# Router weights stored first, weight loads behind the first gathers, eight row buffers with gathers six blocks ahead, down bias added one stage later

**Profiler page.** One profiled execution on the slowest core, in us unless ns is written; L12 is line 12 of the kernel. 1 busy time (PEld: TensorE's weight loads), 2 busy tenths in 40 slices (PEclk: granted clock), 3 DMA queues, 4 the chain that ended last, 5 costly groups with the idle time before them and its releaser, 6 DMA issues. The chain is left out here.

```text
span 1627.7 us, 30594 instructions
## 1 busy us (share of the span) xinstructions
PE 1472.1 (90%) x10597; PEld 1308.0 (80%) x10597; DVE 917.1 (56%) x1788; ACT 673.3 (41%) x1393; POOL 638.9 (39%) x483
## 2 busy tenths in 40 slices
PE   5899999998799999999549998989997899999987
PEld 4799998997789999999538887878884788777776
DVE  5544454441888886433656765666774322367635
ACT  3356555564666664333123333333332211133354
POOL 3444455443876664000215544445543200122223
PEclk9899999998899999999569999999996899999978
DMA  6233344337444441000553454443335000021001
GB/s 220 71 119 110 130 143 143 132 119 255 152 174 173 173 159 40 2 1 21 182 206 51 124 127 125 122 124 57 53 51 155 29 1 1 15 71 33 2 7 46
DMA packets 99908, 159.52 MB, mean 98 GB/s; under 512 B 20722, under 2 KB 70435, under 8 KB 98735
## 3 DMA queue, kind: packets, MB, share of 16 engines
q1 hardware_dynamic: 86126, 138.65, 24.7%
q0 software_dynamic: 13632, 18.91, 7.2%
HBM read 116.40 MB, written 41.13 MB: 97 GB/s over the span
## 5 line engine op out<-in xcount | busy, mean ns | idle before, releaser
L1325 POOL DMA_INDIRECT m_sums<-x_y,m_ids x71 | 116.9, 1647 | 183.7 <-DMA m_sums<-x_y,m_ids 97.6
L928 DVE TENSOR_TENSOR hl<-hf,hh 128x256 fp32r<-128x256 f32 x152 | 126.8, 834 | 0.2 <-ACT hh L897 0.2
L962 DVE TENSOR_TENSOR hf<-bank,ge 128x256 f32<-128x256 f32 x152 | 64.0, 421 | 104.7 <-ACT ge L904 103.0
L739 PE MATMUL bank<-ring,x_hi 128*128 x284 | 118.3, 416 | 4.1 <-DVE x_lo L1519 4.1
L904 ACT ACTIVATE ge<-bank 128x256 f32<-128x256 f32 x152 | 58.4, 384 | 151.9 <-PE bank L741 151.7
L1468 ACT ACTIVATE x_hi<-bank 128x256 fp32r<-128x256 f32 x71 | 27.3, 385 | 220.1 <-PE bank L1407 220.1
L394 POOL TENSOR_TENSOR e_lo<-e_raw,e_hi 128x512 fp32r<-128x512 f32 x48 | 60.5, 1285 | 145.4 <-ACT e_hi L614 145.4
L740 PE MATMUL bank<-ring,x_hi 128*128 x284 | 112.3, 395 | 0.0
L741 PE MATMUL bank<-ring,x_lo 128*128 x284 | 112.1, 395 | 0.0
L372 POOL TENSOR_TENSOR qk<-rc,rs 128x512 f32<-128x512 f32 x64 | 81.3, 1280 | 69.1 <-DVE rs L679 67.9
L739 PE MATMUL bank<-xgh,w0h 128*128 128x256 f32 x304 | 87.7, 289 | 19.5 <-DVE xgl L975 12.1
(11 more groups left out here) (386 smaller groups left out, 4509.7 us busy)
## 6 DMA issues: line engine op xcount, KB each, us to landing
ring<-m_split SPq DMA_DIRECT2D x8, 3072.0 KB, 10.8
m_split<-e_hi SPq DMA_DIRECT2D x48, 256.0 KB, 3.4
m_split<-e_lo SPq DMA_DIRECT2D x48, 256.0 KB, 3.7
w0s<-in_c_Wi SPq DMA_DIRECT2D x11, 1024.0 KB, 7.2
w1s<-in_c_Wi SPq DMA_DIRECT2D x11, 1024.0 KB, 6.7
w2s<-in_c_Wo SPq DMA_DIRECT2D x11, 1024.0 KB, 5.7
wsub<-in_c_wT SPq DMA_DIRECT2D x32, 256.0 KB, 3.3
e_raw<-in_m_guT SPq DMA_DIRECT2D x32, 256.0 KB, 4.2
```

What stands on the lines that cost most here:

```text
L739: pe.matmul(out, w[0], x[0], start=start, stop=False)
L928: dve.tensor_tensor(hl[m % LAG][:, :], hf[m % 2][:, :], hh[m % LAG][:, :].bitcast(F32), ALU.subtract).then_inc(b_hl, 1)
L962: dve.tensor_tensor(hf[f % 2][:, :], banks[2 + f % 2][:, 0:SW], ge[f % 2][:, :], ALU.mult).then_inc(b_hf, 1)
L1325: pool.indirect_dma_start(scr[3], bass.IndirectOffsetOnAxis(ap=ids[:, b:b + 1], axis=0), y[b % YB][:, :], None, bounds_check=N + P - 1, co ...
```

**Timings so far.**

| what | us |
|---|---|
| median of 3 runs (lowest, highest) | 1625.81 (1623.08, 1628.43) |
| the profiled execution's own time | 1629.44 |
| its span | 1627.7 |
| PE busy in the span | 1472.1 (90%) |
| first gate/up matmul of the experts | at 841.28 |
| first addition to `m_sums` issued | at 859.58 |
| last addition of the expert stage issued | at 1226.05 |
| last add of the down bias begins on DVE | at 1234.84 |
| loads of `m_sums` issued (`zT<-m_sums`) | from 1248.05 |
| granted clock 841 to 880, 880 to 920, 920 to 960, 960 to 1000 | 0.94, 1.00, 0.96, 0.91 |

**Computes.**

```python
# hidden_states: 2048 tokens x 256; 8 experts with 512 inner features
logits = x @ router_weight.T + router_bias
topk_logits, topk_idx = jax.lax.top_k(logits, 4)
topk_w = softmax(topk_logits)
combine = zeros((N, 8)).at[arange(N)[:, None], topk_idx].set(topk_w)
gate_up = einsum('nd,ejd->nej', x, gate_up_proj) + gate_up_proj_bias
gate, up = split(gate_up, 2, axis=-1)
gate = minimum(gate, 7.0); up = clip(up, -7.0, 7.0)
act = (up + 1.0) * gate * sigmoid(1.702 * gate)
out = einsum('nei,edi->ned', act, down_proj) + down_proj_bias
y = einsum('ned,ne->nd', out, combine)
...
x = x + y      # then the next stage: a feed-forward with low-rank corrections (lora_ffn)
```

**Modification.** The store of the router weights stands ahead of the loads of ring places 1 and 2, and these loads wait until the third gather has landed. Row buffers grow from four to eight (the four new ones lie in the tile of the stored rows), gathers run six blocks ahead instead of three, result buffers grow from three to four. The products and adds of the down bias move from the end of `experts` to the head of `lora_ffn`; for that the transposed weights and the bias lie in tiles of their own, at four partition offsets, and the wait of ScalarE for the stored rows falls away.

```diff
+Q = P // 4
+XG, AHEAD = 8, 6
-YB = 3
+YB = 4
...
+                db = sb("m_down_bias", [P, D])
+                cbT = sb("m_weightsT", [P, TB])
...
-            xg = [sb(f"x_rows{k}", [P, D + EM], F32, c) for k in range(4)]
-            x_rows = [sem(f"x_rows_in{k}") for k in range(4)]
+            xg = [sb(f"x_rows{k}", [P, D + EM], F32, c) for k in range(XG - 4)]
+            xg += [rows[:, k, :, :].rearrange("p b d -> p (b d)")[:, 0:D + EM] for k in range(4)]
+            x_rows = [sem(f"x_rows_in{k}") for k in range(XG)]
...
-                sp.dma_start(db[:, :], io["m_db"]).then_inc(g_gub, 16)
+                for q in range(NTB):
+                    sp.dma_start(db[Q * q:Q * q + EM, :], io["m_db"]).then_inc(g_gub, 16)
...
         def run_sp(sp):
             for e in range(EM):
                 sp.dma_start(rowb[:, e, :], scr[1][e, :].partition_broadcast(P)).then_inc(b_in, 16)
+            sp.wait_ge(r_cb, 1)
+            sp.dma_start(scr[2][0:N, D:].rearrange("(t p) e -> p t e", p=P), cb[:, :, :]).then_inc(m_cb, 16)
+            sp.wait_ge(x_rows[2], 16)
             load_ring(sp, scr, 1, ring, m_ring)
             load_ring(sp, scr, 2, ring, m_ring)
-            sp.wait_ge(r_cb, 1)
-            sp.dma_start(scr[2][0:N, D:].rearrange("(t p) e -> p t e", p=P), cb[:, :, :]).then_inc(m_cb, 16)
...
-            for k in range(4):
-                act.wait_ge(g_out[k], 16 * (PAIRS // 8))
             for q in range(NTB):
                 act.wait_ge(r_wt_ready, q + 1)
-                act.activation(cbT[:, q * TB:(q + 1) * TB], banks[3 + q][0:EM, :], ACT.Copy).then_inc(r_wt, 1)
+                act.activation(cbT[Q * q:Q * q + EM, :], banks[3 + q][0:EM, :], ACT.Copy).then_inc(r_wt, 1)
...
                 def gather(b):
-                    wait(pool, x_wt, b - 3)
-                    wait(pool, x_tx_ready, b - 3)
+                    wait(pool, x_wt, b - XG + 1)
+                    wait(pool, x_tx_ready, b - XG + 1)
                     gather_rows(pool, scr, ids, xg, x_rows, b)
 
-                for b in range(3):
+                for b in range(AHEAD):
                     gather(b)
                 for i in range(NBK + 2):
-                    if on(i + 3):
-                        gather(i + 3)
+                    if on(i + AHEAD):
+                        gather(i + AHEAD)
                     if 0 <= i - 2 < NBK - LATE:
                         add_rows(pool, scr, ids, y, x_y, x_z, i - 2)
...
# experts: the loop of bias products (PE) and adds (DVE) is taken out at the end; lora_ffn, PE:
+                for n in range(XN):
+                    t, o = n // KT, n % KT
+                    wait(pe, l_b, n - 3)
+                    pe.matmul(banks[n % 4][:, :], db[Q * t:Q * t + EM, o * P:(o + 1) * P], cbT[Q * t:Q * t + EM, :],
+                              start=True, stop=True).then_inc(l_b_ready, 1)
                 pe.wait_ge(l_small, 64)
                 folded(range(FW))
...
# lora_ffn, DVE:
+                for n in range(XN):
+                    dve.wait_ge(l_b_ready, n + 1)
+                    at = x_piece(xT, n)
+                    dve.tensor_tensor(at, banks[n % 4][:, :], at, ALU.add).then_inc(l_b, 1)
                 folded(range(FW))
```

More of the change, by code:

```diff
@@ L155, in build_program @@
                 g_out = [sem(f"g_rows_out{k}") for k in range(4)]
-                db = sb("m_down_bias", [EM, D], F32, c)
                 m_ring = [sem(f"m_ring{k}_in") for k in range(RING)]
@@ L160, in build_program @@
             rowb = sb("m_bias", [P, EM, 2 * IM], F32, c)
-            cbT = rows[0:EM, :, :, :].rearrange("p a b d -> p (a b d)")
             b_in = sem("m_bias_in")
-            xg = [sb(f"x_rows{k}", [P, D + EM], F32, c) for k in range(4)]
-            x_rows = [sem(f"x_rows_in{k}") for k in range(4)]
+            xg = [sb(f"x_rows{k}", [P, D + EM], F32, c) for k in range(XG - 4)]
+            xg += [rows[:, k, :, :].rearrange("p b d -> p (b d)")[:, 0:D + EM] for k in range(4)]
+            x_rows = [sem(f"x_rows_in{k}") for k in range(XG)]
             zT = sb("zT", [P, KT, N], F32, c0, "right")
@@ L171, in build_program @@
             routing = route(nc, io, banks, sb, sem, lg, ident, cols, scr, tables, consts, cbT, rowb, b_in, ring, m_ring, sem("m_weights_out"), g_out, xg, x_rows)
-            experts(nc, io, banks, sb, sem, xT, ident, cols, scr, ring, rowb, db, cbT, b_in, m_ring, tables, consts, x_y, x_z, y, xg, x_rows, routing)
+            experts(nc, io, banks, sb, sem, xT, ident, cols, scr, ring, rowb, b_in, m_ring, tables, consts, x_y, x_z, y, xg, x_rows, routing)
         c1 = ctx.enter_context(ExitStack())
         n_w, n_in = attention1_tensors(sb, sem, c1)
-        lora_ffn(nc, io, banks, sb, sem, xT, zT, acc, ident, oh_lora, n_w, n_in, scr, ids, y, x_y, x_z)
+        lora_ffn(nc, io, banks, sb, sem, xT, zT, acc, ident, oh_lora, n_w, n_in, scr, ids, y, x_y, x_z, db, cbT)
         f_w, f_in = adapter_tensors(sb, sem, ctx)
@@ L1100, in _ @@
                 dve.tensor_copy(gi[:, KT:2 * KT, :], sT[:, :, 0:N:S]).then_inc(g_step, 1)
-                dve.wait_ge(g_gub, 32)
+                dve.wait_ge(g_gub, 16 * (1 + NTB))
                 ub = gub[:, :].rearrange("p (e q) -> p e q", e=EM)[:, :, JT:]
@@ L1315, in gather_rows @@
 def gather_rows(pool, scr, ids, xg, x_rows, b):
-    pool.indirect_dma_start(xg[b % 4][:, :], None, scr[2], bass.IndirectOffsetOnAxis(ap=ids[:, b:b + 1], axis=0),
-                            bounds_check=N + P - 1).then_inc(x_rows[b % 4], 16)
+    pool.indirect_dma_start(xg[b % XG][:, :], None, scr[2], bass.IndirectOffsetOnAxis(ap=ids[:, b:b + 1], axis=0),
+                            bounds_check=N + P - 1).then_inc(x_rows[b % XG], 16)
 def add_rows(pool, scr, ids, y, x_y, x_z, b):
@@ L1335, in places, with experts @@
     return {b + k: v for k, v in enumerate(values)}
-def experts(nc, io, banks, sb0, sem, xT, ident, cols, scr, ring, rowb, db, cbT, b_in, m_ring, tables, consts, x_y, x_z, y, xg, x_rows, routing):
+def experts(nc, io, banks, sb0, sem, xT, ident, cols, scr, ring, rowb, b_in, m_ring, tables, consts, x_y, x_z, y, xg, x_rows, routing):
     ids, after, slot_of, end, hot, cum, past, num_of, ps = tables
@@ L1357, in experts @@
             "x_up_clipped", "x_gelu", "x_act"))
-        x_bias_ready, x_bias = sem("x_down_bias_ready"), sem("x_down_bias_added")
         x_ta_ready, x_ah, x_al, x_down = (sem(n) for n in (
@@ L1403, in rows_transposed @@
                 def rows_transposed(b):
-                    pe.wait_ge(x_rows[b % 4], 16 * (b // 4 + 1))
+                    pe.wait_ge(x_rows[b % XG], 16 * (b // XG + 1))
                     wait(pe, x_xl, b)
                     for k in range(KT):
-                        mm = pe.transpose(banks[4][:, k * P:(k + 1) * P], xg[b % 4][:, k * P:(k + 1) * P], ident[:, :])
+                        mm = pe.transpose(banks[4][:, k * P:(k + 1) * P], xg[b % XG][:, k * P:(k + 1) * P], ident[:, :])
                     mm.then_inc(x_tx_ready, 1)
@@ L1436, in _ @@
                         down(i - 2)
[L1437 to L1441, removed]
             @block.gpsimd
@@ L1522, in weight @@
                 def weight(b):
-                    dve.wait_ge(x_rows[b % 4], 16 * (b // 4 + 1))
+                    dve.wait_ge(x_rows[b % XG], 16 * (b // XG + 1))
                     wait(dve, x_y, b - 1)
-                    dve.tensor_tensor(wp[b % 2][:, :], xg[b % 4][:, D:], hot[:, b, :], ALU.mult).then_inc(x_pick, 1)
+                    dve.tensor_tensor(wp[b % 2][:, :], xg[b % XG][:, D:], hot[:, b, :], ALU.mult).then_inc(x_pick, 1)
                     dve.wait_ge(x_pick, b + 1)
@@ L1565, in _ @@
                         act_lo(i - 1)
[L1566 to L1570, removed]
 def attention1_tensors(sb, sem, c):
@@ L1589, in load_attention1, with lora_ffn @@
         sp.dma_start(w[n][:, :, :], io[name].rearrange("(k p) n -> p k n", p=P)).then_inc(n_in, 16)
-def lora_ffn(nc, io, banks, sb0, sem, xT, zT, acc, ident, oh_lora, n_w, n_in, scr, ids, y, x_y, x_z):
+def lora_ffn(nc, io, banks, sb0, sem, xT, zT, acc, ident, oh_lora, n_w, n_in, scr, ids, y, x_y, x_z, db, cbT):
     with ExitStack() as c:
@@ L1626, in lora_ffn @@
                              "l_lowo_hi", "l_lowo_lo", "l_out_ready", "l_out_copied"))
+        l_b_ready, l_b = sem("l_down_bias_ready"), sem("l_down_bias_added")
         FW, FO = KT * 2, FT // 2
@@ L1696, in _ @@
                     t, o = n // KT, n % KT
+                    wait(pe, l_b, min(XN, n + 5))
                     if o == 0:
@@ L1838, in folded @@
                         dve.scalar_tensor_tensor(at, bank, 2.0, at, ALU.mult, ALU.add).then_inc(l_f, 1)
+                for n in range(XN):
+                    dve.wait_ge(l_b_ready, n + 1)
+                    at = x_piece(xT, n)
+                    dve.tensor_tensor(at, banks[n % 4][:, :], at, ALU.add).then_inc(l_b, 1)
                 folded(range(FW))
                 for n in range(XN):
+                    if n == 0:
```

(1 more changed line is left out.)

**Effect.** Faster: a run takes 0.82% less time than it did.

The changed kernel takes 1611.94 us (median; 1610.76 to 1615.64) against 1626.21 us of the kernel before, timed beside it: a ratio of 0.9918, with a 95% interval of 0.9894 to 0.9941. That is 14.3 us less. The profiled execution of the changed kernel took 1612.02 us.

What follows compares the result with a forecast made beforehand. The prediction took TensorE's blocks and GpSimd's single stream of gathers and additions, holding each other up, as the bound. Start 4 + loop 15 + end 6 = 25 us, less some 2, gave 23 us: 1603 us, range 1592 to 1617.

Steps and rivals of the forecast that it cites:

- the limit that was set to the gain, the chain of additions: Expert stage: GpSimd's additions, each waiting for the one before to land, limit the loop's gain to 15 us, not 24.
- The loop: Expert blocks: six blocks of lead remove nearly all of 24 us of TensorE's waits for gathers, but gain only 15 us.
- two chains that hold each other up: First gather to loads of the sums: a late addition delays the gather behind it, and TensorE waits; 36.3 us for gathers.
- The start: Before the first block: store ahead of ring loads, first gather some 7 us earlier, first block gains only about 4 us.
- late landings: Additions in the expert loop landing late while the ring is loaded: some 30 to 40 us, which stay.
- The dips of TensorE's clock: Expert loop: the clock's dips follow TensorE's waits for gathers, and six blocks of lead take nearly all away; no separate size.
- The end: End of the expert stage: 8.83 us of bias products leave; about 6 us of the 9 stay hidden in the next stage.
- The fuller next stage: Stage after the experts: taking in the bias products and adds loses some 2 us of the gain.
- The fear that the later ring loads would collide with the first blocks: Ring loads, 27 us later, collide with gathers and additions; second expert's weights come late: about 1638 us, chance 0.03 slower.

**Why the prediction was right or wrong.**

The forecast was 1603 us, 23 us faster; the kernel came to 1611.94 us, 14.3 us faster by the medians and 17.5 us in the profiled executions. The direction held, and so did the limit that was set to the gain, the chain of additions. The loop and the end of the stage gave less than forecast, and the loop's gain did not come by the way that was forecast. The loop is the distance from the first to the last addition issued in the expert stage, 68 intervals.

The main cause of the gain is the longer lead of the gathers. With gathers three blocks ahead alone put back (the shallow gathers, below), the loop went from 357.4 back to 367.3 us and the kernel took 1621.26 us, with a ratio to the kernel before of 0.9953 (0.9935 to 0.9971) where the whole change has 0.9918 (0.9894 to 0.9941); the two intervals just overlap. Of the 16.7 us that the profile shows up to the loads of the sums, 9.1 went with that one part.

The way was forecast as two chains that hold each other up: when an addition lands late, the next gather is issued late, TensorE runs out of rows, and the loop gets longer. TensorE's waits for rows did go, 24 us of them beyond the first, and nine waits of 18.5 us in all came back with the shallow gathers. But they were not what the additions waited for. Before, from the tenth addition on, each result had been written 3.6 us or more before its addition was issued, and 58 of these 60 additions were issued within 0.9 us of the landing of the one ahead. In these rows of the kernel before, the result of the first is added by the third, which waited until the second had landed (at 1155.07):

```profile
1148.64 0.48 ACT L1484 ACTIVATE x_y<-bank,x_weight 128x256 f32<-128x256 f32 x1 [0.31 <-PE bank L741]
1149.93 1.75 POOL L1325 DMA_INDIRECT m_sums<-x_y,m_ids  x1 [1.67 <-DVE x_weight L1527]
1155.93 1.59 POOL L1325 DMA_INDIRECT m_sums<-x_y,m_ids  x1 [2.87 <-DMA m_sums<-x_y,m_ids]
```

So from there on the additions held up TensorE, and TensorE did not hold up the additions. The loop's 9.0 us are shorter landings: the five beside a reload of the weight ring, 3 MB each, took 48.9 us together before and 49.2 after, but the other 63 took 4.09 us each before, 3.93 after, and 4.10 with the shallow gathers alone put back. Why a longer lead of the gathers shortens them stays open, and the loop's part of the forecast came true as far as it did partly by luck. One thing goes along with it: ordinary landings of over 4.4 us number 9 before, 14 with the shallow gathers and 4 in the changed kernel, and of the 48 in seven traces (all but that with half of the additions) 47 fall together with a transfer on the instruction queue, against 158 of the 398 shorter ones. No run took these transfers away.

*The start, forecast at 4 us: right as far as the first matmul.* Counted from the head of routing, the first gate/up matmul came 4.4 us earlier and the first addition 4.6 us. With the old order of store and ring loads put back, the first matmul lost 3.6 us but the loads of the sums only 1.3 us, since the loop itself took 355.2 in place of 357.4 us; the time was 1615.84 us. With the shallow gathers, whose loop was as long as before, the first addition was still 4.8 us early, and the chain behind it kept that. How much of the start the changed kernel keeps, the times leave open.

*The loop, forecast at 15 us: 9.0 us.* It was put that 68 additions at 4.66 us each, "at best", make 317 us, and 30 to 40 us of late landings stay on top. The late landings were sized well: the five intervals at the ring reloads take 53.5 us together, 30.2 us more than five of 4.66. But the other 63 intervals take 4.82 us on average (before: 4.97), not 4.66: 10 us more. A short interval was taken for the usual one; the median in the kernel before was 4.78. Against TensorE's own pace, 4.93 us a block, the five gaps cost 29 us and the other 63 intervals catch up by 0.11 us each, 7 us. Of the 22 us that are left at the end, 11 are TensorE's delay (its last result is written at 1208.3 us, against 1197.4 with every second addition left out), and by the other 11 the additions have fallen behind its results.

That the additions bound the loop, and the reloads lengthen them, was shown from both sides. Without the five reloads the 68 intervals took 336.6 us, none of them over 6.7 us, and the kernel 1594.42 us. With the additions of every second block left out, and the reloads kept, the blocks ran at 4.93 us and the kernel took 1587.84 us. TensorE, freed of its waits for rows, ended its last expert product 18 us earlier than before; the last addition of the stage was issued 13.3 us earlier (1226.05 - 1212.75).

The dips of TensorE's clock were to go with its waits. They moved more than they went: over the expert blocks the granted clock was 0.97 of full speed before and 0.98 after; from 960 to 1000 us it rose from 0.91 to 1.00, the higher of its two levels throughout (TensorE busy for 34.2 and then 38.3 of the 40 us), and from 1000 to 1040 us it fell from 1.00 to 0.95 (busy for 40.0 and then 35.0).

*The end, forecast at 6 us for the bias products: 3.1 us, and not for that reason.* Before, the stage ended with the bias adds. Now it ends 6.5 us after its last addition was issued, 11.5 us after TensorE's last expert product, and the bias products fit into that wait wherever they stand: put back behind the last block they took 5.34 us, and the loads of the sums came no later (0.3 us earlier). The longer lead of the gathers and the moved bias pay for the same microseconds. Since the profile with the shallow gathers kept 3.7 us at the end (18.35 against 22.00 us from the last addition of the stage to the loads), moving the bias may be worth that much where TensorE ends at the same time as the additions; this was not run by itself.

*The fuller next stage, forecast as 2 us lost: nothing lost.* From the loads of the sums to the end it is 378.6 us against 379.6.

*The fear that the later ring loads would collide with the first blocks:* they ran from 835 us, and the first eight intervals of additions stayed between 4.7 and 5.6 us. The waits show only one for SyncE's signal that an expert's weights are there, the one ahead of the first block.

**What to carry to other kernels.**

Where one instruction stream issues both the loads of a pipeline and its ordered stores, look first at what the stores wait for. If each goes out when the one ahead has landed, and its data has long been ready, the compute engine's waits for loads are a consequence and not the loop's cost. Deeper loads take the stores' late landings off the compute engine until the result buffers are full, but the chain of stores sets the end, and its usual interval, not a short one, tells how much can come back. Before crediting two parts of a change with their full gains, ask which of them would still end last when the other is done. And take distances from a common mark in the unchanged part when single executions are compared by a few microseconds.

**What the runs showed of the hardware.**

A small addition beside a 3 MB load lands only when the load does. In the changed kernel each of the five additions at a ring reload was issued between 0.4 us before and 2.3 us after the reload, and landed 0.2 to 0.4 us behind it, 8.9 to 10.9 us after its own issue. The stretches of the kernel after, around the reload issued at 1070.95 us (the last three columns are the granted clock of TensorE, the share of the DMA engines' time and what they moved):

```profile
core 0: us, PE busy (x) PEld busy (x) DVE busy (x) ACT busy (x) POOL busy (x), PEclk, DMA share, GB/s
1070.00:1075.00 5.00, 5.00 (x33) 4.42 (x33) 3.61 (x9) 2.03 (x6) 2.87 (x3) 1.00 0.86 233
1075.00:1080.00 5.00, 5.00 (x33) 4.40 (x32) 3.56 (x9) 2.02 (x6) 1.06 (x1) 1.00 1.01 416
...
1084.00:1090.00 6.00, 4.88 (x31) 4.37 (x32) 4.41 (x10) 1.92 (x4) 3.79 (x3) 1.00 0.29 47
```

And the queues of the same kernel, 1069 to 1086 us (packets, MB, share):

```profile
q1 hardware_dynamic: 144, 3.15, 48.3%
q0 software_dynamic: 404, 0.55, 17.9%
...
ring<-m_split SPq DMA_DIRECT2D x1, 3072.0 KB, 11.4
m_sums<-x_y,m_ids POOLq DMA_INDIRECT x3, 3.8
```

All DMA engines are busy for some ten microseconds. The reload lands 11.4 us after its issue, and the addition issued 2.3 us behind it holds up the next one until the load is through, where additions at other times land in 3.8 us. The Trainium skill, page "DMA: Bandwidth & Descriptors", section "Issuing engines are not separate DMA queues", says that transfers started by different engines run on the same 16 DMA engines and interleave; the share of 1.01 agrees with the first half. In these rows a packet of the reload holds 22 KB on average (3.15 MB in 144) and one of the gathers and additions 1.4 KB (0.55 MB in 404). The section "Queues, rings and completion order" of that page of the Trainium skill says that each engine takes turns between its queues by whole packets. Whether the unequal packets are what holds the additions up was not tried; no run here shows it.

The other thing not expected: the expert stage stays open for some time behind its last addition, though none of its instructions waits for that to land. The next stage began 6.5 us after that addition's issue in the changed kernel (1212.75 to 1219.26), with the bias products put back (1212.79 to 1219.31), without reloads (1194.51 to 1201.02), with the old order of transfers at the start and with three result buffers, and 5.9 us after it with the shallow gathers (1222.20 to 1228.14). The addition itself had landed 2.1 to 2.8 us before the next stage began. What GpSimd waits for until then, the landing or something else, no run here takes apart.
